# ScalarE takes layer-norm statistics inside the group stage; router sums move behind the factors; top-k settles three bits a round

**Trace summary.** One profiled execution on the slowest core, in us unless ns is written; L12 is line 12 of the kernel. 1 busy time (PEld: TensorE's weight loads), 2 busy tenths in 40 slices (PEclk: granted clock), 3 DMA queues, 4 the chain that ended last, 5 costly groups with the idle time before them and its releaser, 6 DMA issues.

```text
span 3615.2 us, 81728 instructions
## 1 busy us (share of the span) xinstructions
PE 3019.8 (84%) x18820; PEld 2294.2 (63%) x18820; DVE 2624.8 (73%) x6591; ACT 1578.6 (44%) x3781; POOL 2146.5 (59%) x2304
## 2 busy tenths in 40 slices
PE   4777756999997988888888859999999994049998
PEld 2444435777776766766767747777777773038887
DVE  6888886555565888888878849999999998751111
ACT  4444414666665444444444433333333333763332
POOL 1444453767775676677666767777777774014333
PEclk7889987999999999999999989999999997559999
DMA  5777735889998777777777768888888884351111
GB/s 171 242 259 250 254 132 184 308 304 304 312 309 275 241 247 233 235 235 249 236 244 229 244 225 272 277 277 277 276 278 275 277 277 144 132 168 54 54 52 44
DMA packets 427482, 818.33 MB, mean 226 GB/s; under 512 B 45499, under 2 KB 203191, under 8 KB 427256
## 3 DMA queue, kind: packets, MB, share of 16 engines
q1 hardware_dynamic: 348376, 559.80, 50.3%
q0 software_dynamic: 78880, 256.49, 18.6%
HBM read 459.96 MB, written 356.17 MB: 226 GB/s over the span
## 4 chain that ended last, share of the span: by engine, by line
PE 39%; POOL 17%; DVE 16%; issue 13%; DMA 4%; POOLq 4%; ACT 4%; SPq 2%; DVEq 1%; ACTq 0%
POOL acc L728 16%; PE ps L948 11%; PE ps L1135 5%; PE ps L1125 5%; PE ps L961 4%; POOLq L725 3%; PE ps L957 2%; PE ps L995 2%; PE ps L1004 2%; DVE acc L1490 2%; DMA acc<-bucket_rows 1%; PE ps L1009 1%; DVE stats L1701 1%; PE ps L969 1%; PE ps L871 1%
## 5 line engine op out<-in xcount | busy, mean ns | idle before, releaser
L695 POOL DMA_INDIRECT sorted_rows<-rowbuf,posu x896 | 1036.3, 1157 | 556.4 <-ACT rowbuf L1261 310.6
L1082 PE MATMUL ps<-rowbuf,mainbuf 128*128 128x256 f32 x3584 | 843.2, 392 | 31.6 <-DVE mainbuf L1822 26.2
L1822 DVE TENSOR_SCALAR mainbuf<-cols,rowbuf 128x128 f32<-128x128 f32 x1792 | 817.1, 526 | 62.3 <-DMA rowbuf<-sorted_rows 51.9
L728 POOL TENSOR_TENSOR acc<-acc,node 128x256 f32 x896 | 672.7, 751 | 195.4 <-POOL acc L728 159.3
L1082 PEld LDWEIGHTS ps<-rowbuf,mainbuf 128*128 128x128 f32 x3584 | 622.7, 189 | 252.0 <-DVE mainbuf L1822 177.1
L948 PE MATMUL ps<-mainbuf 128*128 128x256 bf16 x5376 | 703.2, 277 | 46.7 <-ACT rowbuf L1261 38.7
L1261 ACT ACTIVATE rowbuf<-ps 128x512 f32<-128x512 f32 x896 | 525.3, 595 | 306.6 <-PE ps L948 293.7
L948 PEld LDWEIGHTS ps<-mainbuf 128*128 128x128 bf16 x5376 | 503.8, 99 | 172.3 <-ACT rowbuf L1261 64.3
L1341 ACT ACTIVATE node<-ps 128x512 f32<-128x512 f32 x448 | 267.5, 597 | 607.4 <-PE ps L1082 513.9
L1648 DVE TENSOR_TENSOR mainbuf<-tabs,cols 128x1664 bf16<-128x1664 f32 (+1 forms) x128 | 241.0, 1883 | 0.0
L1665 DVE TENSOR_SCALAR mainbuf<-mainbuf,lane 128x1024 bf16<-128x1024 bf16 (+1 forms) x256 | 116.1, 454 | 134.1 <-PE ps L948 90.1
(11 more groups left out here) (338 smaller groups left out, 4508.4 us busy)
## 6 DMA issues: line engine op xcount, KB each, us to landing
rowbuf<-sorted_rows SPq DMA_DIRECT2D x448, 516.0 KB, 4.5
mainbuf<-slot_rows_in_window SPq DMA_DIRECT2D x128, 448.0 KB
acc<-bucket_rows SPq DMA_DIRECT2D x128, 416.0 KB, 6.2
sorted_rows<-node SPq DMA_DIRECT2D x105, 258.0 KB, 2.4
mainbuf<-support_rows SPq DMA_DIRECT2D x128, 192.0 KB
sorted_rows<-rowbuf,posu POOLq DMA_INDIRECT x896
node<-in_x SPq DMA_DIRECT2D x104, 128.0 KB, 5.1
sorted_rows<-rowbuf SPq DMA_DIRECT2D x14, 903.0 KB, 4.7
```

Source lines behind the costliest of these rows:

```text
L695: g.indirect_dma_start(pairs_d, bass.IndirectOffsetOnAxis(posu[:, PC * k + c:PC * k + c + 1], 0), rowbuf[:, S * k + 2 * c:S * k + 2 * c + ...
L728: g.tensor_tensor(acc[:, ds(at, C)], acc[:, ds(at, C)], sums[:, k, h * C:(h + 1) * C], ALU.add).then_inc(acc_done, 1)
L1082: last = mm(ps[:, GRP + k, h * C:(h + 1) * C], ohw[:, k % 2, s * P:(s + 1) * P], rowbuf[:, BT * k + s, 0:C], start=t == 0, stop=t == 1)
L1822: v.tensor_scalar(ohw[:, k % 2, s * P:(s + 1) * P], cols[:, :], rowbuf[:, r, C + 1:C + 2], rowbuf[:, r, C:C + 1], ALU.is_equal, ALU.mult). ...
```

**Timings so far.**

| what | us |
|---|---|
| median of 3 runs | 3609.5 (3609.1 to 3618.78) |
| profiled execution, its own time | 3617.02 |
| its span | 3615.2 |

**Reference program.**

```python
xn = _layernorm(x)
x = x + gnn(xn) + mix(xn)           # gnn: segment_sum(edge_weight * (xn @ W)[dst], src)
                                    # mix: attention, layer norm, gelu MLP (+ b2), layer norm
z = _layernorm(x)
weights = z @ wr + br               # one number a node
_, idx = top_k(weights, 6250); sel_idx = idx[:6249]
y = gelu(z[sel_idx] @ w1 + b1) @ w2 + b2
x = x + z + zeros.at[sel_idx].set(y * weights[sel_idx])
```

**Change tried.**

- A table made before the group stage tells ScalarE which tile a step may take. In each step, beside its four copies, ScalarE takes three operations on one tile whose last addition lies at least two steps back: the sum, the negative mean, and the sum of squared differences, and a few turns behind the last step take what is left. The loop of `bn_stats`, products and ScalarE's router sums behind the group stage goes.
- VectorE makes the factors first. Then it takes the router sums of the 98 tiles with one multiply-and-sum operation each. The stored rows no longer carry the router weight; the served block computes it again from the gathered rows.
- The top-k search tests seven thresholds a round and settles three bits, in 12 rounds in place of 16 rounds of two bits, the rounds written out. The prefix sums are one scan each.
- The bias row `b2` of the MLP goes into PSUM as a bf16 matmul of three parts in place of an f32 matmul of one row.

```diff
+        b2_parts = sb("b2_parts", [P, C], BF16)
...
-        prod = rowflat[:, 0:2 * GC].rearrange("p (s t c) -> p s t c", s=2, t=G)
+        NST = NGMAX // RG + 1
+        NTURN = NST + NT
+        turn_of, turn_q, turn_one = (mb[0:1, 4900 + k * NTURN:4900 + (k + 1) * NTURN] for k in range(3))
+        turn_row = mb[0:1, 4900 + 3 * NTURN:4900 + 4 * NTURN].bitcast(I32)
+        dump_v, dump_a = part(2048, 4, C, of=node), part(2304, C, of=node)
+        sum1, mean_n, sum2 = part(4500, NT, of=mb), part(4600, NT, of=mb), newt_t[:, 2, :]
...
-                    last = mm(ps[:, YPS, u * C:(u + 1) * C], onesf[0:1, :], vec[0:1, B2, :], start=False, stop=True)
+                    last = mm(ps[:, YPS, u * C:(u + 1) * C], ones_b[:, :], b2_parts[:, :], start=False, stop=True)
...
-            with pe.Fori(0, 16) as i:
+            with pe.Fori(0, 12) as i:
                 pe.wait_ge(cnt_ready, i + 1)
-                mm(ps[:, 0, 0:3], ones_b[:, :], cntb[:, :], start=True, stop=True).then_inc(cnt_mm, 1)
-            pe.wait_ge(cnt_ready, 17)
+                mm(ps[:, 0, 0:8], ones_b[:, :], cntb[:, :], start=True, stop=True).then_inc(cnt_mm, 1)
...
             steps = act.value_load(meta[0:1, 1:2], min_val=1, max_val=NGMAX // RG + 1)
+            act.wait_ge(norm_set, 1)
+            turns = act.value_load(tki[0:1, 6:7], min_val=2, max_val=NTURN)
+
+            def stat(i, c, k):
+
+                act.wait_ge(stat_done, 3 * i + STAT0 + k)
+                if k == 0:
+                    A(dump_a, acc[:, ds(c * C, C)], ACT.Copy, accum_out=sum1[:, ds(c, 1)]).then_inc(stat_done, 1)
+                if k == 1:
+                    A(mean_n[:, ds(c, 1)], sum1[:, ds(c, 1)], ACT.Copy, scale=-1.0 / C).then_inc(stat_done, 1)
+                if k == 2:
+                    A(dump_a, acc[:, ds(c * C, C)], ACT.Square, bias=mean_n[:, ds(c, 1)],
+                      accum_out=sum2[:, ds(c, 1)]).then_inc(stat_done, 1)
+
             with act.Fori(0, steps) as i:
+                c = act.value_load(turn_row[0:1, ds(i, 1)], min_val=0, max_val=NT - 1)
                 for k in range(KB):
                     act.wait_ge(grp_mm, GRP0 + RG * i + 2 * k + 2)
                     act.wait_ge(acc_done, RG * i + 2 * k + 2)
                     A(sums[:, k, :], ps[:, GRP + k, :], ACT.Copy).then_inc(sums_ready, 1)
-
-
-            with act.Fori(0, NG // 2) as i:
-                for s in range(2):
-                    act.wait_ge(prod_ready, 2 * i + s + 1)
-                    for t in range(G):
-                        A(prod[:, s, t, :], prod[:, s, t, :], ACT.Copy,
-                          accum_out=wts[:, ds(2 * G * i + G * s + t, 1)]).then_inc(prod_read, 1)
+                    if k > 0:
+                        stat(i, c, k - 1)
+            act.wait_ge(acc_done, ACC0 + RG * steps)
+            act.sem_inc(passed, 1)
+            with act.Fori(steps, turns) as i:
+                c = act.value_load(turn_row[0:1, ds(i, 1)], min_val=0, max_val=NT - 1)
+                for k in range(3):
+                    stat(i, c, k)
...
-                A(rowbuf[:, s * G:(s + 1) * G, C], wts[:, ds(G * n, G)], ACT.Copy).then_inc(rows_ready, 1)
...
-            act.wait_ge(norm_set, 3)
+            act.wait_ge(norm_set, 4)
...
-            chain.inc(v.tensor_tensor(vec[0:1, B2, :], vec[0:1, B2, :], vec[0:1, DIAG, :], ALU.add))
+            chain.inc(v.tensor_tensor(vec[:, B2, :], vec[:, B2, :], vec[:, DIAG, :], ALU.add))
+            chain.inc(v.memset(b2_parts[:, :], 0.0))
             chain.wait()
+
+            for k in range(3):
+                b_, r_ = b2_parts[32 * k:32 * k + 1, :], vec[32 * k:32 * k + 1, B2, :]
+                for _ in range(k):
+                    v_link(v.tensor_copy(b_, r_))
+                    v_link(v.tensor_tensor(r_, r_, b_, ALU.subtract))
+                v_link(v.tensor_copy(b_, r_))
...
+            dve.wait_ge(gb_in, 16)
+            chain.inc(v.tensor_copy(tk[0:1, 7:8], meta[0:1, 1:2]))
+            chain.inc(v.memset(turn_one, 1.0))
+            chain.inc(v.memset(turn_of[:, 0:1], 0.0))
+            chain.inc(v.memset(turn_of[:, NST:NTURN], float(NT)))
+            v_link(v.tensor_copy(turn_of[:, 1:NST],
+                                 gb_row[0:1, 1:1 + RG * (NST - 1)].rearrange("a (i k) -> a i k", k=RG)[:, :, 0]))
+            chain.inc(v.tensor_scalar(turn_of[:, 0:NST], turn_of[:, 0:NST], 1.0 / C, None, ALU.mult))
+            v_link(v.tensor_scalar(turn_q[:, 0:NST], cols[0:1, 0:NST], tk[0:1, 7:8], float(NT), ALU.is_ge, ALU.mult))
+            v_link(v.tensor_tensor(turn_of[:, 0:NST], turn_of[:, 0:NST], turn_q[:, 0:NST], ALU.add))
+            v_link(v.tensor_scalar(turn_of, turn_of, float(NT), None, ALU.min))
+            v_link(v.tensor_tensor_scan(turn_q, turn_one, turn_of, 0.0, ALU.add, ALU.min))
+            chain.inc(v.tensor_scalar(turn_of, turn_q, 1.0, float(NT), ALU.is_lt, ALU.mult))
+            v_link(v.tensor_scalar(turn_one, turn_q, float(NT), None, ALU.is_ge))
+            chain.inc(v.tensor_reduce(tk[0:1, 7:8], turn_one, AX.X, ALU.add))
+            chain.inc(v.scalar_tensor_tensor(turn_row, turn_q, -1.0, turn_of, ALU.add, ALU.add))
+            chain.wait()
+            v_link(v.tensor_scalar(tki[0:1, 6:7], tk[0:1, 7:8], -1.0, float(NTURN + 1), ALU.mult, ALU.add))
+            v.sem_inc(norm_set, 1)
...
-            wr_ = vec2[:, WR:WR + 1, :].to_broadcast([P, G, C])
-            with dve.Fori(0, NG // 2) as i:
-                chain.enter(i, 2 * (2 * G + 1))
-                for s in range(2):
-                    n = 2 * i + s
-                    for t in range(G):
-                        chain.inc(v.bn_stats(stats[:, t, :], acc[:, ds(n * GC + t * C, C)]))
-                    dve.wait_ge(prod_read, G * (n + 1))
-                    v.tensor_tensor(prod[:, s, :, :], acc[:, ds(n * GC, GC)].rearrange("p (t c) -> p t c", t=G), wr_,
-                                    ALU.mult).then_inc(prod_ready, 1)
+            turns = dve.value_load(tki[0:1, 6:7], min_val=2, max_val=NTURN)
+            dve.wait_ge(stat_done, 3 * turns + STAT0)
+            dve.sem_inc(passed, 1)
+            chain.inc(v.tensor_scalar(mv[:, :, 0], mean_n, -1.0, None, ALU.mult))
+            v_link(v.tensor_scalar(mv[:, :, 1], sum2, 1.0 / C, None, ALU.mult))
+            inv_sqrt(mv[:, :, 1], rstd[:, :], newt_t[:, 0, :], newt_t[:, 1, :])
+
+            v.scalar_tensor_tensor(minus, mv[:, :, 0], -1.0, rstd[:, :], ALU.mult, ALU.mult).then_inc(norm_set, 1)
+            v.tensor_scalar(twice, rstd[:, :], 1.0, None, ALU.add).then_inc(norm_set, 1)
+            v.sem_inc(norm_set, 1)
+            for t in range(NT):
+                if t % 4 == 0:
                     chain.wait()
-                    dve.sem_inc(passed, 1)
-                    for t in range(G):
-                        chain.inc(v.bn_aggr(mvs[:, t, :], stats[:, t, :]))
-                    chain.wait()
-                    v_link(v.tensor_copy(mv[:, ds(G * n, G), :], mvs[:, :, :]))
-            chain.leave(NG // 2)
-            dve.wait_ge(prod_read, PROD0 + NT)
-            inv_sqrt(mv[:, :, 1], rstd[:, :], newt_t[:, 0, :], newt_t[:, 1, :])
-
+                chain.inc(v.tensor_tensor_reduce(dump_v[:, t % 4, :], acc[:, t * C:(t + 1) * C], vec2[:, WR, :], 1.0, 0.0,
+                                                 ALU.mult, ALU.add, wts[:, t:t + 1]))
+            chain.wait()
             v_link(v.tensor_reduce(tk[:, 5:6], vec2[:, WR, :], AX.X, ALU.add))
             v_link(v.tensor_scalar(scr[:, 0:NT], mv[:, :, 0], tk[:, 5:6], None, ALU.mult))
             v_link(v.tensor_tensor(wts[:, :], wts[:, :], scr[:, 0:NT], ALU.subtract))
             v_link(v.tensor_tensor(wts[:, :], wts[:, :], rstd[:, :], ALU.mult))
             v_link(v.tensor_scalar(wts[:, :], wts[:, :], br_c[:, 0:1], None, ALU.add))
...
-            key, taken = tki[:, 0:1], tki[:, 1:2]
-            v_link(v.memset(key, 0))
-
-            def decode(c, sign, thr):
-                v_link(v.tensor_scalar(sign, c, 31, None, ALU.arith_shift_right))
-                v_link(v.tensor_scalar(sign, sign, -1, SIGN, ALU.bitwise_xor, ALU.bitwise_or))
-                v_link(v.tensor_tensor(thr, c, sign, ALU.bitwise_xor))
-
-            with dve.Fori(0, 16) as i:
-                chain.enter(i, 12)
-                pair = bits[:, ds(15 - i, 1), 0:3].rearrange("p a k -> p (a k)")
-                turn = bits[:, ds(15 - i, 1), 3:6].rearrange("p a k -> p (a k)")
-                v_link(v.tensor_tensor(candi[:, 0, :], key.to_broadcast([P, 3]), pair, ALU.bitwise_or))
-                decode(candi[:, 0, :], candi[:, 1, :], candi[:, 2, :])
-                for k in range(3):
-                    chain.inc(v.tensor_scalar(hits[:, k, :], wm, cands[:, 2, k:k + 1], None, ALU.is_ge))
-                chain.wait()
+
+            key = tki[:, 3:4]
+
+            def counted(r, n):
                 with nc.allow_low_precision("counts below 128"):
-                    v.tensor_reduce(cntb[:, :], hits, AX.X, ALU.add).then_inc(cnt_ready, 1)
```

(102 more changed lines are left out.)

**Estimate beforehand.** It took the tail as mostly a serial VectorE run, and the main stage's path as shared by TensorE (88% busy) and VectorE. Sum: 3609.5 - 71 (tail) - 20 (bias) + 2, about 3,520 us, range 3,485 to 3,555.

**Effect.** Faster: a run takes 2.7% less time than it did.

The changed kernel takes 3516.97 us (median of 8 runs, 3511.65 to 3522.1) against 3616.13 us for the kernel before in the same runs: ratio 0.973, 95% interval 0.9718 to 0.9742. The prediction was 3,520 us. The profiled execution took 3518.93 us, its span is 3517.2 us.

A forecast was written before the change was run, and what follows sets the result against it.

The forecast's parts named there:

- the tail: From the last addition to the served block's first transposition, 203 us of mostly serial VectorE work: about 71 us saved.
- That ScalarE's operations fit into the group stage: Group stage: three more ScalarE operations, about 1.5 us in a 7.6 us step, fit behind its copies; pace kept.
- The strongest way to slower: Group stage: ScalarE's extra work delays copies GpSimd awaits, about 112 steps grow over 1 us each, near 3,630 us; slower 0.02.
- Statistics, factors and weights, 86 to 52 us: Tail, first part: some 6 us of statistics, 5 of factors, about 38 of router sums, 3 of small operations.
- The 98 router sums: Tail, behind the factors: about 38 us, from 1.1 ns an element and 413 ns per 256-element operation.
- The top-k rounds, 66 to 35 us: Tail: ten rounds of about 3.1 us and two short ones come to 35 us, so 31 us go.
- The scans save 7 us: Tail: the two scans save about 7 us.
- ScalarE's rows stay just off the path: Tail: ScalarE's writing of all rows, about 100 us, starts earlier and stays just off the path.
- The bias product, 20 us: Main stage: bf16 costs about a quarter of f32's 68 us in 49 blocks; of some 50 us saved, 20 count.
- The table ahead of the group stage, up to 3 us: Ahead of the group stage: making the table costs up to 3 us.

**Why the prediction was right.**

The prediction said 3,520 us, and the kernel took 3516.97 us (ratio 0.973). That the two are so close is in part luck. The sum started from 3609.5 us, a median of three runs, and took off 89 us; beside the changed kernel the one before took 3616.13 us, and the gain was 99 us. The mechanism was right, and the gain was put 10 us too low, most of it in the tail (71 us put, 78.8 us won). The main cause: in the group stage ScalarE had idle time, 69 of 100 us, and the layer-norm statistics of all tiles were moved into it; the wait from the last addition to the factors fell from 80.0 us (3028.67 to 3108.71) to 6.4 us (3009.90 to 3016.31). Taking the very same ScalarE operations behind the last addition instead gave 3753.85 us, 132 us slower than the kernel before on that chip. So it is the place that pays, not a cheaper way of taking them. The statistics moved with the router sums left ahead of the factors weren't tried, so what the new order alone is worth stays open. Step by step:

- **That ScalarE's operations fit into the group stage.** Right. In 600 us of the stage ScalarE worked 264.01 us in place of 187.51, about 1.0 us more a step where 1.5 was put. TensorE, busy 590 and 589 of these 600 us, held the pace in both. The whole stage grew by 2.6 us, near the scatter between programs. The strongest way to slower, 1 us more a step, didn't occur.
- **Statistics, factors and weights, 86 to 52 us.** The measure is 86.4 (3028.67 to 3115.12) to 49.7 us (3009.90 to 3059.63). Two turns were left, not three, and the factors took 3.7 us, not 5. The 98 router sums came to 36.8 us for 38 estimated; of the two figures given for it, 1.1 ns an element makes 28 us and 413 ns an operation 40 us, so only the second is near. They took back half of the 73.6 us that the statistics had given.
- **The top-k rounds, 66 to 35 us.** Mis-sized by 4 us, the price of a round and of the two short ones: a long round took 2.85 us (3060.92 to 3063.77), not 3.1, and the search 31.2 us (3059.63 to 3090.83). The two long operations of a round took 0.87 us each for 0.9 put; the rate named for them, 1.1 ns an element, gives 0.75 us, and 0.9 came true because each operation also has a fixed part (294 elements took 462 ns, 1,792 took 2,009 ns; the line through the two gives an estimate of 0.87 us for 686). The rest of a round was put too high.
- **The scans save 7 us.** The places went from 14.3 (3181.38 to 3195.68) to 7.2 us (3090.83 to 3098.04). In all the tail won 78.8 us where 71 were predicted.
- **ScalarE's rows stay just off the path.** Right, and this is the condition under which the rest counts. The program lets the gather of served rows wait for the last store of ScalarE's rows. In the two runs where that wait ended last, the gather came 5.3 us behind ScalarE's last row operation (3223.92 to 3229.23 us, 3135.59 to 3140.89 us). After the change that would be 3122 us (3116.55 and 5.3), and the gather was issued at 3129.0 us for VectorE's list: 7 us of room. Leaving the router sums out, 36.8 us of VectorE's run, won 7.2 us of the tail. Put alone on the kernel before, the new search and scans made the kernel 11 us faster (ratio 0.997, 0.9957 to 0.9983), with VectorE waiting 16.7 us for ScalarE's rows; put back into the changed kernel, the old ones cost 33 us by the ratios and 38.4 us in the tail. What differs is VectorE's start: in the kernel before the search began 1 us behind ScalarE's first row operation (3115.12 and 3114.19 us), in the changed kernel 39.5 us behind it (3059.63 and 3020.14 us), with the router sums in between. So the 42 us that search and scans save on VectorE pay for the 36.8 us of router sums that now stand behind the factors; from the factors to the served block the kernel won only 5.2 us.
- **The bias product, 20 us.** In size it came out, 21.4 us to the first addition, but the 20 us had no working behind them, and two errors offset each other. The saving on TensorE was put at 50 us; by its rows it is (36.1/26 - 14.7/27) x 49 = 41 us, since the bf16 product takes 0.39 of the old one's time and not a quarter. And on one other chip the first addition came only 12 to 16 us earlier with the new product than with the old. So a third to a half of 41 us reached the path, where 20 of 50 were put. The rest went into longer waits of TensorE for VectorE: its two large ones rose from 110.5 us together (28.6 and 81.9) to 141.8 us (80.6 and 61.2). Changed alone, the product gave a ratio of 0.993 (0.9911 to 0.995), 18 to 32 us.
- **The table ahead of the group stage, up to 3 us.** It cost nothing. VectorE made it from 2130.2 to 2133.8 us and then waited 13.1 us more for the first sorted rows.

The Trainium skill prices a ScalarE activation at 186 + 0.833 N ns with immediate operands and about 93 ns more for each per-partition operand ("ScalarE: Activation LUTs", What ACT_TABLE_LOAD costs). For 256 elements that is an estimate of 399 and 492 ns; the trace has 408 ns for the sum and 499 ns for the square with its bias, so it agrees. The trace also has an instruction of about 190 ns behind each of the two, which reads the accumulator. The f32 product of one row took 426 ns a record in the kernel before, the f32 products of 128 rows and as many columns beside it 392 and 442 ns. The Trainium skill says of the loading of weights that its time goes by their columns and that the row count doesn't matter ("TensorE: Matmul & The Clock Gate", Step-by-step: what each phase is for). The trace agrees in the main: the load of the one-row f32 weights took 182 ns, loads of 128 rows beside it 190, 191 and 226 ns.

**What to carry to other kernels.**

Before work is moved to an idle engine, read which engine has idle time in that stage, and whether the loop's pace is held elsewhere; here ScalarE was busy 31 of 100 us, took on 13 more, and the pace stayed. When several engines run beside each other into one wait, compute the end of each: shortening one pays only up to the next, and the same edit, the new search and scans, was worth 10 us or 38 us depending on how far ahead of it the other engine had started. Here a bias of one row in f32 cost TensorE as much as a full f32 product (426 ns a record beside 392 and 442); its three parts in bf16, spread over rows of one product, cost 0.39 of it.

**What the runs showed of the hardware that was not expected.**

- The same loop of the old search ran at two paces. In the kernel before a round took 4.08 us; with only the bias product changed it took 3.85 us (3125.23 to 3129.08 us). Every operation kept its length; VectorE's idle time ahead of the round's first operation was 12.4 us in 15 rounds in the one and 8.9 us in the other. With the old search put back into the changed kernel it was the faster pace again. Both of these traces come from one other chip than the kernel before's, so it isn't shown whether the program or the chip makes the difference. The cause stays open; the rounds written out have no such gap.
- A scan runs at about half the pace of other VectorE operations: 98 elements took 358 ns, against 256 ns for an addition of 98. The 102 ns between them are about one more step of 1.04 ns an element. The Trainium skill says that the built-in scan runs at half throughput ("DVE: opcode table, instruction layouts, handler registers and perf-mode slots", Datapath and trigger behaviour), and the trace agrees.
- The length of the main stage differs between programs and chips by about as much as the bias product changes it: the first addition came between 2151.9 and 2172.1 us in the five programs with the new bias product, so the 21.4 us of one pair of traces are good to perhaps 10 us.
